# Differential attention with routed experts: turned sums in their own banks, normalised tokens kept in DRAM, scatters at a pair's two ends

## What was changed

Three things change. The transposed sums and `combine` use `ps_o` in place of `ps_x`: the next pair's first value product, not its first side part, waits for `combine`. `project_tokens` writes `xT` directly from PSUM, without the tile `turned` and its DMA, and stores the normalised tokens in DRAM; attention loads those, and GpSimd no longer normalises them. Of a tile's four scatters two come after the cuts of blocks 0 and 1, and two after the last cuts.

```diff
@@ project_tokens, SyncE @@
         def group(g, p, loads=True):
+            sp.wait_ge(xn_done, g + 1)
             if loads:
-                sp.wait_ge(xn_done, g + 1)
-                sp.dma_start(x_in[:, p], x_tiles[bass.ds(g + 2, 1)]...
+                sp.dma_start(x_in[:, p], x_tiles[g + 2]).then_inc(x_loaded[p], 16)
-            sp.wait_ge(lo_done, g + 1)
-            sp.dma_start(xT[:, :, :, bass.ds(g * GRP, GRP)].bitcast(F32), turned[:, p].bitcast(F32)
-                         ).then_inc(kept[p], 16)
+            sp.dma_start(xn_tiles[g], xn[:, p]).then_inc(xn_saved[p], 16)
@@ VectorE @@
+            if g >= 2:
                 dve.wait_ge(xt_in_psum, g - 1)
+                dve.wait_ge(xn_saved[p], 16 * (g // 2))
...
-            nc.vector.tensor_tensor(turned[:, p, 1], ps_t[p][:], turned[:, p, 0].bitcast(F32), ALU.subtract
+            nc.vector.tensor_tensor(xT[:, 1, :, g * GRP:(g + 1) * GRP], ps_t[p][:],
+                                    xT[:, 0, :, g * GRP:(g + 1) * GRP].bitcast(F32), ALU.subtract
@@ ScalarE @@
-            if not isinstance(g, int) or g >= 2:
-                act.wait_ge(kept[p], 16 * (g // 2))
-            nc.scalar.activation(turned[:, p, 0], ps_t[p][:], ACT.Copy).then_inc(hi_done, 1)
+            nc.scalar.activation(xT[:, 0, :, g * GRP:(g + 1) * GRP], ps_t[p][:], ACT.Copy).then_inc(hi_done, 1)
@@ attention, GpSimd @@
-        def finish_token(n, p):
+        def take_rows(n, p):
             pool.wait_ge(token_loaded[p], (n // NB) * 16 + 16)
-            pool.tensor_copy(token_norm[:, p], mean_std[:, bass.ds(n, 1), :]...
             pool.tensor_copy(token_rows[:, p], rows[:, bass.ds(n * TOP_K, TOP_K)]).then_inc(token_ready, 1)
-            pool.tensor_scalar(token[:, p], token[:, p], token_norm[:, p, 0:1], token_norm[:, p, 1:2],
-                               ALU.subtract, ALU.mult).then_inc(token_ready, 1)
...
         def step(n, p, adds=True, splits=True, stages=True, clears=()):
+            take_rows(n, p)
             for c in range(QB):
                 for h in range(2):
                     cut_diagonal(n, c, h)
-                if c == 3:
-                    finish_token(n, p)
-                if c >= QB - TOP_K:
-                    scatter_token(n, p, c - (QB - TOP_K))
+                if c < 2:
+                    scatter_token(n, p, c)
...
+            for k in range(2, TOP_K):
+                scatter_token(n, p, k)
             for e in clears:
                 clear_rest(e)
@@ attention, TensorE: side, value, turn_out @@
             if m == 0:
                 pe.wait_ge(stacked, 192 * (n + 1))
-                if isinstance(n, int) and n == 1:
-                    pe.wait_ge(max_turned, 1)
-                elif not isinstance(n, int) or n > 1:
-                    pe.wait_ge(ob_done, n - 1)
+            if m == 1:
+                wait(pe, max_turned, n)
...
             if c == 0 and bank == 0:
                 pe.wait_ge(v_staged, n + 1)
-                wait(pe, o_copied, n)
+                wait(pe, ob_done, n)
...
             pe.wait_ge(o_copied, n + 1)
-            if isinstance(n, int) and n == NPAIR - 1:
-                pe.wait_ge(ob_done, n)
-            else:
-                pe.wait_ge(max_turned, n + 2)
             for i in range(QB):
-                last = nc.tensor.transpose(ps_x[:, i * P:(i + 1) * P], o_raw[:, i * P:(i + 1) * P], ident[:])
+                last = nc.tensor.transpose(ps_o[:, i * P:(i + 1) * P], o_raw[:, i * P:(i + 1) * P], ident[:])
@@ attention, VectorE: combine @@
-            turned = ps_x[:].rearrange("q (i f) -> q i f", f=P)
+            turned = ps_o[:].rearrange("q (i f) -> q i f", f=P)
```

More of the change, by code:

```diff
@@ L72, in build @@
     slot_out = nc.dram_tensor("slot_results", (NROW, D), F32, kind="Internal").ap()
+    xn_dram = nc.dram_tensor("tokens_normed", (T, D), F32, kind="Internal").ap()
     with ExitStack() as whole:
@@ L100, in build @@
         x_tiles = x.rearrange("b (g t p) d -> (b g) p t d", p=P, t=GT)
-        x_rows = x.rearrange("b (t p) d -> (b t) p d", p=P)
+        xn_rows = xn_dram.rearrange("(t p) d -> t p d", p=P)
         out_tiles = out.rearrange("b (g t p) d -> (b g) p t d", p=P, t=GT)
@@ L115, in build @@
                     project_tokens(nc, ctx, x_tiles, (lq1, lk1, lq2, lk2), wvT, wr, xT, v_all, scores_r, ident,
-                                   lam_sum, rms_eps, wqk, pair_weights, mean_std)
+                                   lam_sum, rms_eps, wqk, pair_weights, mean_std,
+                                   xn_dram.rearrange("(g t p) d -> g p t d", p=P, t=GT))
                 with ExitStack() as ctx:
@@ L121, in build @@
                           (woT, we1, we3, we2, ws1, ws3, ws2), w_raw, wo_raw, raw_loaded, wo_loaded, xg, xg_loaded,
-                          o_free, x_rows, mean_std, rows, slots, scattered,
+                          o_free, xn_rows, rows, slots, scattered,
                           blank, padded)
@@ L130, in project_tokens @@
 def project_tokens(nc, ctx, x_tiles, lams, wvT, wr, xT, v_all, scores_r, ident, lam_sum, rms_eps, wqk,
-                   pair_weights, mean_std):
+                   pair_weights, mean_std, xn_tiles):
     sb = lambda n, s, d=F32: ctx.enter_context(nc.sbuf_tensor(n, s, d))
@@ L140, in project_tokens @@
     std = sb("std", [P, NT])
-    turned = sb("turned", [P, 2, 2, DC, GRP], F32R)
     wv_raw = sb("wv_raw", [P, DC, NV])
@@ L159, in project_tokens @@
         "xt_in_psum", "hi_done", "lo_done", "v_in_psum", "v_copied", "r_copied"))
-    kept = [sem(f"kept{i}") for i in range(2)]
+    xn_saved = [sem(f"xn_saved{i}") for i in range(2)]
     lam_a, lam_b = sem("lam_a"), sem("lam_b")
@@ L170, in group @@
         def group(g, p, loads=True):
+            sp.wait_ge(xn_done, g + 1)
             if loads:
-                sp.wait_ge(xn_done, g + 1)
-                sp.dma_start(x_in[:, p], x_tiles[bass.ds(g + 2, 1)].rearrange("g p t d -> (g p) t d")
-                             ).then_inc(x_loaded[p], 16)
-            sp.wait_ge(lo_done, g + 1)
-            sp.dma_start(xT[:, :, :, bass.ds(g * GRP, GRP)].bitcast(F32), turned[:, p].bitcast(F32)
-                         ).then_inc(kept[p], 16)
+                sp.dma_start(x_in[:, p], x_tiles[g + 2]).then_inc(x_loaded[p], 16)
+            sp.dma_start(xn_tiles[g], xn[:, p]).then_inc(xn_saved[p], 16)
         for g in range(2):
@@ L194, in _ @@
         for p in range(2):
-            sp.wait_ge(kept[p], 16 * (NG // 2))
+            sp.wait_ge(xn_saved[p], 16 * (NG // 2))
     @block.gpsimd
@@ L220, in normalise @@
             dve.wait_ge(rstd_done, g + 1)
-            if not (isinstance(g, int) and g < 2):
+            if g >= 2:
                 dve.wait_ge(xt_in_psum, g - 1)
+                dve.wait_ge(xn_saved[p], 16 * (g // 2))
             for t in range(GT):
@@ L327, in values @@
             for t in range(GT):
-                cols = slice(t * P, (t + 1) * P)
+                cols = slice(g * GRP + t * P, g * GRP + (t + 1) * P)
                 n = 0
@@ L332, in values @@
                         n += 1
-                        last = nc.tensor.matmul(ps_v[:, t, 0:NV], turned[:, p, a, c, cols], b[:, c, :],
+                        last = nc.tensor.matmul(ps_v[:, t, 0:NV], xT[:, a, c, cols], b[:, c, :],
                                                 start=(n == 1), stop=(n == 3 * DC))
@@ L519, in attention @@
 def attention(nc, ctx, wqk, pair_weights, xT, xT_dram, v_all, ident, lam_sum, o_dram,
-              late_weights, w_late, wo_late, raw_loaded, wo_loaded, xg, xg_loaded, o_free, x_rows, mean_std,
+              late_weights, w_late, wo_late, raw_loaded, wo_loaded, xg, xg_loaded, o_free, xn_rows,
               rows, slots, scattered, blank, padded):
@@ L549, in attention @@
     token_rows = sb("token_rows", [P, NB, TOP_K], I32)
-    token_norm = sb("token_norm", [P, NB, 2])
     ps_s = [ctx.enter_context(nc.psum_tensor(f"ps_s{i}", [P, S], F32)) for i in range(2)]
@@ L564, in attention @@
     token_loaded = [sem(f"token_loaded{i}") for i in range(NB)]
-    norm_ready, token_ready, token_seen = sem("norm_ready"), sem("token_ready"), sem("token_seen")
+    token_ready, token_seen = sem("token_ready"), sem("token_seen")
     part_seen, exp_seen = sem("part_seen"), sem("exp_seen")
@@ L645, in load_token @@
                 sp.wait_ge(scattered[p], 16 * TOP_K * (t // NB))
-            sp.dma_start(token[:, p], x_rows[bass.ds(t, 1)].rearrange("t p d -> (t p) d")
+            sp.dma_start(token[:, p], xn_rows[bass.ds(t, 1)].rearrange("t p d -> (t p) d")
                          ).then_inc(token_loaded[p], 16)
@@ L730, in add_heads @@
             pool.tensor_tensor(o_pair[:, p], o_a[:], o_b[:], ALU.add).then_inc(o_done, 1)
-        def finish_token(n, p):
+        def take_rows(n, p):
             pool.wait_ge(token_loaded[p], (n // NB) * 16 + 16)
-            pool.tensor_copy(token_norm[:, p], mean_std[:, bass.ds(n, 1), :].rearrange("p t s -> p (t s)")
```

(7 more changed lines are left out.)

## What the kernel has to compute

```python
x  = L0_attn_x                        # (4, 1024, 256)
xn = layernorm(x)
# attention: 8 heads, 16 half heads of 16; causal
q, k, v = xn @ wq.T, xn @ wk.T, xn @ wv.T
attn = softmax(q k / sqrt(dh) + causal)              # per half head
attn = attn[:, :8] - attn[:, 8:] * lmbda
o = rmsnorm(attn @ v) * (1 - L_INIT)                 # per head
a = o @ wo.T
# feed forward: 16 experts, top 4 of the router's softmax, and a shared expert
g = silu(xn @ we1[e]) * (xn @ we3[e]) * cw[e]
f = shared(xn) / 5 + (sum over e of g @ we2[e]) * 4 / 5
return x + a + f
```

## The kernel as it stood

| what | before |
| --- | --- |
| median of 3 runs | 1416.11 us (1414.44 to 1416.69) |
| profiled execution | 1413.97 us, span 1412.2 us |
| PE busy | 1259.2 us (89%) |
| DVE, ACT, POOL busy | 879.3, 611.8, 534.5 us |
| 150 to 1010 us (attention): PE, DVE, ACT, POOL busy | 810.31, 534.85, 370.67, 386.10 us |
| granted TensorE clock in that stretch | 0.98 |
| one scatter on POOL (L747, mean of 128) | 1011 ns |
| one token normalisation on POOL (L740) | 1.22 us |

### One profiled run, no edit

The page is one execution under the profiler, slowest core; times in us unless marked ns, Lnnn a source line. Parts: engine busy times, 40 slices in busy tenths (PEclk is TensorE's granted clock), DMA queues, the critical chain, the costliest instruction groups (busy, mean ns, idle before and its releaser), DMA issues. The chain is left out here.

```text
span 1412.2 us, 22716 instructions
## 1 busy us (share of the span) xinstructions
PE 1259.2 (89%) x6756; PEld 808.6 (57%) x6756; DVE 879.3 (62%) x2312; ACT 611.8 (43%) x1061; POOL 534.5 (38%) x993
## 2 busy tenths in 40 slices
PE   5527999999999999999999999893898999999985
PEld 4424454444544544544544544442887888888874
DVE  7675666666666666666666666535545444478875
ACT  3203444444343444444443443344556555445441
POOL 0010544544534444445445344552000000177775
PEclk9857999999999999999999999995999999999997
DMA  6616345344354353453443443565445455346673
GB/s 218 211 25 161 86 106 124 90 115 111 96 121 102 94 125 97 104 127 89 112 117 91 120 105 87 160 207 181 146 160 168 158 167 162 119 151 232 211 239 100
DMA packets 155782, 190.55 MB, mean 135 GB/s; under 512 B 50193, under 2 KB 111121, under 8 KB 154641
## 3 DMA queue, kind: packets, MB, share of 16 engines
q1 hardware_dynamic: 142608, 153.44, 39.5%
q0 software_dynamic: 13056, 35.67, 7.8%
HBM read 73.43 MB, written 56.62 MB: 92 GB/s over the span
## 5 line engine op out<-in xcount | busy, mean ns | idle before, releaser
L936 ACT ACTIVATE probs<-ps_s 128x512 f32<-128x512 f32 (+7 forms) x512 | 308.6, 648 | 404.3 <-PE ps_s L839 366.7
L856 PE MATMUL ps_o<-probs,v_ones 128*64 128x512 f32 (+3 forms) x1536 | 333.4, 513 | 6.0 <-POOL probs L718 5.8
L985 DVE CUSTOM_DVE_ANT_0 masked_part<-ps_x,mask 128x384 bf16<-128x384 f32 (+2 forms) x442 | 219.2, 498 | 150.4 <-PE ps_x L815 141.7
L718 POOL TENSOR_SCALAR_AFFINE_SELECT probs<-probs 128x128 f32<-128x128 f32 x512 | 147.8, 293 | 405.4 <-ACT probs L936 400.5
L815 PE MATMUL ps_x<-stack 96*128 96x512 f32 (+1 forms) x632 | 239.3, 398 | 17.9 <-DVE o_b L1016 13.0
L1203 POOL DMA_INDIRECT picked<-slot_results,rows x128 | 133.1, 1040 | 306.7 <-DMA slot_results<-ys 263.6
L815 PEld LDWEIGHTS ps_x<-stack 96*128 96x128 f32 x632 | 115.0, 190 | 233.6 <-DVE part_max L985 139.1
L839 PE MATMUL ps_s<-stack 97*128 97x512 f32 (+3 forms) x768 | 236.8, 372 | 5.2 <-issue 2.2
L839 PEld LDWEIGHTS ps_s<-stack 97*128 97x128 f32 x768 | 132.2, 193 | 57.6 <-issue 20.6
L988 DVE TENSOR_REDUCE part_max<-ps_x 128x1 f32<-128x512 f32 x190 | 131.1, 690 | 51.0 <-PE ps_x L815 51.0
L747 POOL DMA_INDIRECT slot_tokens<-token,token_rows x128 | 129.5, 1011 | 49.1 <-issue 48.7
(11 more groups left out here) (192 smaller groups left out, 2135.2 us busy)
## 6 DMA issues: line engine op xcount, KB each, us to landing
stack<-qk_hi SPq DMA_DIRECT2D x256, 128.0 KB
xs<-slot_tokens SPq DMA_DIRECT2D x72, 256.0 KB, 2.8
slot_results<-ys SPq DMA_DIRECT2D x72, 256.0 KB, 2.0
stack<-qk_lo SPq DMA_DIRECT2D x128, 128.0 KB
xT<-turned SPq DMA_DIRECT2D x8, 1024.0 KB, 5.4
tokens_turned<-xT SPq DMA_DIRECT2D x32, 256.0 KB, 2.7
xg<-tokens_turned SPq DMA_DIRECT2D x8, 1024.0 KB
x_in<-in_L_attn_x SPq DMA_DIRECT2D x8, 512.0 KB, 5.3
```

The lines of the kernel that those rows point to most:

```text
L718: pool.affine_select(out=probs[:, at, c * P:(c + 1) * P], in_=probs[:, at, c * P:(c + 1) * P], compare_op=ALU.is_ge, fill=0.0, base=0, pat ...
L856: last = nc.tensor.matmul(ps_o[h * 64:(h + 1) * 64, q0:q1], v_ones[:, p, c, :], probs[:, (2 * c + h) % NP, q0:q1], start=(c == 0), stop=(c ...
L936: nc.scalar.activation(probs[:, s % NP, c * P:S], ps_s[h][:, c * P:S], ACT.Exp, scale=SCALE).then_inc(exped, 1)
L985: nc.vector.tensor_tensor_reduce(masked_part[:, m % 4, 0:width], part, mask[:, GRP - width:GRP], 1.0, -3e38, ALU.add, ALU.max, out).then_i ...
```

## A guess before measuring

The prediction took TensorE to pace each pair of heads in the attention stage, at about 26 us. Three terms of 1.5 us summed to a gain of 4.5 us, giving 1411.6 us, range 1405 to 1417.

## On the chip

Run time stayed within half a per cent, up by 0.47%.

The changed kernel takes 1422.19 us (median of 7 runs, 1420.73 to 1425.91), the kernel before 1416.69 us in the same comparison (7 runs, 1413.1 to 1417.87): ratio 1.0047, 95% interval 1.0032 to 1.0061, so 0.5% slower. The profiled execution of the changed kernel took 1422.19 us.

The account below looks back on a forecast made before the run.

Parts of the forecast that it names:

- Moved sums, 1.5 us: Attention pairs: the 0.45 us wait for combine goes but mostly returns as waiting for exponentials; 0.05 us a pair, some 1.5 us.
- GpSimd, net gain 1.5 us: Attention: TensorE's 5.8 us of waits for cuts mostly go, less the cost of later scatters; net gain 1.5 us.
- The price of 1.2 us: Pairs ending with clears: one more scatter ahead costs about 1.2 us in each of the three that have a successor.
- First stage, 1.5 us: First stage: the copy into xT goes, half as many bytes are written to DRAM, VectorE's x_in waits shrink; 1.5 us.
- The slower outcome that the prediction named: Attention: early scatters hold up the next block's cuts, TensorE loses about 0.2 us in 32 pairs; about 1420 us; slower 0.06.

## Review

### Why the prediction was wrong

The prediction was 1411.6 us, a gain of 4.5 in three equal terms (moved sums, GpSimd, first stage); the kernel took 1422.19 us, 5.5 more than the kernel before. The two profiled executions differ by 8.3 us: 5.7 lie in the last four pairs and the stretch behind them, 3.4 in the feed-forward stage, which stays open, and 0.3 in the other pairs; the first stage gave back 1.2.

**The main cause is GpSimd's queue at the end of the last pairs.** The last four of the 32 pairs, 29 to 32, end with four clears, and behind three of them another pair follows. There six indirect DMAs, two scatters and four clears, of 1.27 us each, stand between a pair's last cuts and the next pair's first ones, where there were five. GpSimd comes to the first cuts 7.81 us after the last ones instead of 6.23, TensorE waits 1.72, 2.23 and 2.39 us for them, its clock falls to half, and pairs 30 and 31 take 29.66 and 29.33 us instead of 26.15 and 26.71. Moving the scatters of the last four pairs alone, in the kernel before, made it slower, 1419.87 against 1415.9 us, a ratio of 1.0029 (1.0010 to 1.0048). Putting them back in the changed kernel brought pairs 30 and 31 down to 26.31 and 26.44 us and the time to 1417.96 us. Taking the clears out of that place, with the rest of the change kept, made it faster than the kernel before, 1403.8 against 1415.22 us.

**Moved sums, 1.5 us: the mechanism was right, but nothing was gained.** The prediction held that the wait of the next pair's first score tile for `combine`, 0.45 us in each pair, would return as a wait for exponentials, since ScalarE runs without a gap there, all but 0.05 us of it. It returned entirely: an ordinary pair takes 25.96 us after 25.95. With only the sums put back, the wait was there again with 12.5 us and the time was 1421.16 us, close to the changed kernel's 1422.19.

**GpSimd, net gain 1.5 us: the step that failed.** It was said that most of the 5.8 us of waits for cuts would go, and that one more scatter ahead costs 1.2 us in each of the three pairs behind clears. The waits for scatters between the last cuts did go (pair 29 gained 1.95 us, where before a scatter had stood idle for 3.00 us ahead of its issue), but the waits for cuts came to 7.0 us in all, pairs 30 to 32 took 81.67 us instead of 75.62, and the stretch behind the last pair 1.60 us more. That is the loss of 5.7 us in place of the gain. Not all of it is the scatters': moved alone they made pairs 30 to 32 3.2 us longer, and with only the sums put back these pairs were 1.1 us shorter than in the changed kernel; the remaining 1.7 us were not taken apart. The price of 1.2 us was wrong in three ways:

- The wait grew by 1.1 us, near the price, only at the one place that had waited before. At the other two TensorE had not waited for first cuts, and it now waits 2.23 and 2.39 us. About half of that is GpSimd: the first value product starts 1.03 and 1.09 us later after the copy of the pair before. The rest is TensorE, which is ready 1.20 and 1.30 us earlier: before, it had waited 0.88 us for late cuts at the end of each of the two pairs ahead, and the clock behind that stood at 0.55 in 909 to 911 us and 0.50 in 937 to 940; now that wait is 0.17 us and the clock 1.00, in 908 to 912 and 937 to 942 us. So what was gained at a pair's end came back as a wait at the next one's begin.
- A wait was priced at its length. With seven needless products on TensorE during each of these waits the first value product began no earlier (886.73 us after 886.68), yet the last three pairs took 74.58 us instead of 81.67, all at a clock of 1.00: 7.1 us of these pairs in the changed kernel are products at the lower clock. In the changed kernel the granted clock is 1.00 ahead of the first wait and 0.50 in 889 to 893 us, and a value product, four matmuls, that takes 1.08 us at 1.00 takes 1.98. The Trainium skill, page "TensorE: Matmul & The Clock Gate", Part 1, says that the clock has a full rate of 2.4 GHz and a throttled one of 1.2, set by how busy the engine has been. This trace agrees, with a clock of 1.00 and then 0.50 around a wait.
- GpSimd's own end was left out. Behind the last pair the six DMAs stand ahead of the last addition of heads, which the stage's end waits for: from the last copy to the first load of slots it took 11.21 us instead of 9.61, and 8.18 with the clears moved inside the pair.

**First stage, 1.5 us: the direction was right.** The first exponential came 1.16 us earlier in the profiled execution, and 0.4 to 1.5 us earlier in the five other traces of kernels with this part of the change; VectorE's waits for `x_in` fell from 5.2 to 3.7 us.

**What stays open.** In two traces of the changed kernel the feed-forward stage, whose code the change doesn't touch, took 448.4 and 448.2 us, in the kernel before 445.0. With the scatters of the last pairs put back it took 448.4 as well, and that kernel was still slower than the one before by 1.0020 (1.0003 to 1.0037); with the needless products it took 444.6, with the sums put back 446.1, with the clears moved 441.4. No part of the change makes these 3 us by itself. The traces show where they arise: in the three with 448 us TensorE waits 3.8 us for VectorE's normalised sums (`on`) some 365 us into the stage. In the first trace of the changed kernel it is this one:

```profile
1339.34 1.97 PE L1441 MATMUL ps_c<-ident,on 128*128 128x128 f32 x8 [3.82 <-DVE on L1324]
```

Behind it the clock is 0.60 in 1341 to 1346 us. The kernel before has such a wait, of 3.80 us, only 41 us further on in the stage, and the kernel with the clears moved has none. What puts this wait earlier or later wasn't found.

The slower outcome that the prediction named, at about 1420 us, was that the two scatters after the first cuts hold up the next block's cuts in every pair. The time came out near that figure, but by luck: an ordinary pair didn't change, and the loss lies in the last pairs and behind them.

### What to carry to other kernels

Work that leaves the middle of an iteration for its end is put ahead of the next iteration's first handoff: add up the whole queue of that engine from its last handoff to the next one, in every kind of iteration, above all the last ones with extra work, and at the stage's end. A wait of TensorE can cost more than its length where the products behind it run at the lower clock, as here; price it by rows at that clock. A gain that brings one engine earlier to a handoff is lost again if the other side comes later there. And a wait that stands shortly before another engine's bound is worth what that bound leaves of it: here 13 us of waits were worth nothing.

### What the runs showed of the hardware

A wait of 1.72 us was followed by about 6 us at a falling and then halved clock (0.65 in 887 to 889, 0.50 in 889 to 893 us; 0.50 is 1.2 GHz), and with seven products of 512 columns in that wait, 1.75 us of work, it stayed at 1.00. The length of one wait alone doesn't decide it: in the kernel before, TensorE stood for 1.64 us until 879.78, and the clock was 1.00 from 878 to 907 us; with the late scatters alone moved, a shorter wait, 1.59 us until 887.68, was followed by 0.72 in 889 to 895 us. An indirect DMA on GpSimd cost 1.27 us from one to the next, 0.97 at work and 0.30 ahead of it, whether it scattered a token tile or cleared rows. In both kernels traced that scatter tokens after the sixth block's cuts of pair 29, the kernel before and the one with the late scatters put back, that scatter stood 3.00 and 3.01 us ahead of its issue; why wasn't tried.
